# Late heads in the channel stage's memory, later key and value pieces, and two channel sequences in turns

## The chip, the cores and the metric

The kernel runs on all 8 NeuronCores of one Trainium2 chip. Each core has eight of the 64 sequences (512 tokens) and works on them alone. The metric is the device time of the slowest core in microseconds (us). A core has five engines: TensorE (PE, matmuls), VectorE (DVE), ScalarE (ACT), GpSimd (POOL), and SyncE (SP), whose queue issues the DMAs. The engines work through their own instruction streams strictly in order and wait for each other with semaphores.

## The reference, cut to what matters

Four residual layers on x (64 sequences x 64 tokens x 256 channels) with a context c of the same shape, all in float32. The helpers that split heads and the parts that the change doesn't touch are left out.

```
x = L0(x, c)            # cross-attention, 16 heads of 16, gated
x = L1(x, c)            # cross-attention, 16 heads of 16, then an MLP (gelu, 256 -> 1024 -> 256)
x = L2(x, c)            # attention over channels, below
x = L3(x, c, c)         # two wide cross-attentions (16 heads of 128), then an MLP

def L2(x_c, x_s):       # per sequence: 64 tokens as "channels" C, 256 features as positions T
    Mn = Wn @ inorm(x_c) + bn;  Mm = Wm @ inorm(x_s) + bm;  Ml = Wl @ x_s + bl
    A = softmax(einsum('bct,bcs->bts', Mn, Mm))
    return Wo @ einsum('bcs,bts->bct', Ml, A) + bo + x_c

def wide(x, c):         # h = layernorm(x); heads of 128, one learned key and value added
    q, k, v = h @ wq + bq, [c @ wk + bk, bias_k], [c @ wv + bv, bias_v]
    return x + (softmax(q k^T / sqrt(128)) v) @ wo + bo
```

## The kernel before, in words

A core's 512 tokens are four tiles of 128, and each tile holds two sequences, one in each half of the 128 partitions (`HALVES`). The stages follow one another: narrow attention (L0 and L1), `mlp0`, `channel` (L2), `wide0` and `wide1` (L3's first and second wide attention; the code counts them from 0), `mlp1`. Weights are split into a high and a low part of fp32r, and a product is three matmuls of such parts (`split_products`, L177). The order of the work is written out by hand: every engine's function for a stage loops over slots or gaps, and tables (`FILL`, `SPLIT`, `LATE`, L48 to L147) say at which step a piece of other work is put in.

**Key and value pieces.** While PE works on x, it also computes the keys and values of the wide stages from c. They come in 16 units (a pair of heads each; units 0 to 7 belong to `wide0`, 8 to 15 to `wide1`), four pieces a unit: two keys (a head each, read out by ACT, `read_key` L1027) and two values (half of the tokens each, read out by DVE, `read_value` L1336). `place_pieces` (L131 to L135) sets their steps; `key_or_value` (L516) issues one. A piece goes to `kv_bank`, or every second one around a stage's start to `turn_bank` (`IN_TURN_BANK`, L151), and waits until the piece before it in its bank is read (`wait_piece_read`). Piece 23 is the last of unit 5, and pieces 60 to 63 are unit 15, which heads 14 and 15 of `wide1` need.

**Channel stage.** For each of the eight sequences PE computes scores (`channel_score`, L786: two matmuls of 64x128 weights and 256 columns, into `score_banks[b % 2]`), DVE takes the maximum (L1556), ACT the exponent (L1189), DVE normalises (L1562, L1566), PE transposes (`channel_turn`, L797, into the one `turn_bank`), ACT reads that (L1197), and PE attends (`channel_attend`, L806: two matmuls of 128x64 weights and 256 columns into one half of a bank). Every matmul of float32 shows as two records. Slot s has the scores of sequence s, the pieces placed there, the transposition of s - 2 and the attention of s - 3; slot 3 has the query matmul of the second half of x (L782) as well, which needs DVE's scaled rows (L1371, slot 2, behind the maximum of sequence 2 and the normalisation of sequence 1). Two transpositions of normalised x (`turn_normal`, L477, L473) lead to `wide0`.

**Wide stages.** A gap (L921) has two heads a and a + 1: scores (L858), then the attention (L885) of the pair before, queries of the next pair (read out by ACT, L1220), transpositions (L871) of the normalised probabilities (POOL, L1809), and projections of the pair before (`wide_project`, L889, L905). Step 3 gap + 0, 1, 2 are three places for pieces in it; "turn", "late", "last" and "first" are places at the start of a stage ("first" lies between queries 0 and 1). A projection of a head falls into two halves of tokens of six matmuls each. In `wide1` the last eight heads are projected late, in halves, in the order of `LATE`:

```
LATE[7, "first"], LATE[7, "last"] = [(9, 0), (9, 1), (10, 0), (10, 1), (11, 0), (11, 1)], [(12, 0), (13, 0)]
```

(9, 0) is the first half of head 9; "first" of gap 7 stands ahead of its transpositions, "last" behind them. When the first halves of all heads are done, DVE adds them to x (L1631) and starts the statistics for `mlp1` (L1356 and on), up to `turn_normal("x5", 0)`. Late heads need memory of their own: `wide_head` (L318) puts heads 10 to 13 into `kv_hi`/`kv_lo`, which are free once the last piece is done, and 14 and 15 into `cT_hi`/`cT_lo`. ACT copies a head's high part (L1242), DVE its rest (L1622).

Of the kernel before, what the change touches and what calls it, by code (L numbers as in the profile page):

```python
# [7 lines left out]
P = 128  # L8
SEQS, SEQ, D = 64, 64, 256
KT = D // P  # L10
TOK = SEQS * SEQ // CORES
TILES = TOK // P
UNITS = TOK // SEQ
# [35 lines left out]
LATE[6, "first"], LATE[6, "last"] = [(8, 0)], [(8, 1)]  # L49
LATE[7, "first"], LATE[7, "last"] = [(9, 0), (9, 1), (10, 0), (10, 1), (11, 0), (11, 1)], [(12, 0), (13, 0)]  # L50
LATE[8, "first"], LATE[8, "last"] = [(12, 1), (13, 1)], [(14, 0), (15, 0), (14, 1), (15, 1)]
# [82 lines left out]
place_pieces(20, "wide0", ["turn", "turn", "late", "first", *range(3, 26), 26])  # L134
place_pieces(48, "wide1", ["turn", "turn", "late", "last", 2, 3, 5, 6, 8, 9, 11, 12, 13, 14, 15, 17])  # L135
# [23 lines left out]
assert all(PLACES.index(place) < PLACES.index(("wide1", 18)) for place in FILL)  # L159
# [41 lines left out]
def cross_attention_stack(nc, a, out):  # L201
    with ExitStack() as ctx:
# [48 lines left out]
        channel_key, channel_value = sbuf("channel_key", [P, 2, HALF_TILES, D]), sbuf("channel_value", [P, 2, HALF_TILES, CT, P])  # L251
        channel_probs, channel_probsT = sbuf("channel_probs", [P, CHANNEL_DEPTH, CT, D]), sbuf("channel_probsT", [P, 2, CT, D])
        channel_query = sbuf("channel_query", [P, 2, HALF_TILES, D])
# [64 lines left out]
        def wide_head(i, h):  # L318


            spare_at = h - (HEADS - DEFERRED + 2)
            if i == 0 or spare_at < 0:
                return head_hi[:, h % 2, :], head_lo[:, h % 2, :]
            if spare_at >= 2 * KV_SLOTS:
                return cT_hi[:, spare_at - 2 * KV_SLOTS, :], cT_lo[:, spare_at - 2 * KV_SLOTS, :]
            part = slice(spare_at % 2 * TOK, (spare_at % 2 + 1) * TOK)
            return kv_hi[:, spare_at // 2, part], kv_lo[:, spare_at // 2, part]
# [140 lines left out]
        def _(pe):  # L468
# [317 lines left out]
            def channel_score(b):  # L786
                u, t, s = b // 4, b // 2 % 2, HALVES[b % 2]
                pe.wait_ge(front_read[u], front_use(u, "query") + 1)
                wait_count(pe, c_exped, b - 1)
                if b == 0:  # L790
                    pe.wait_ge(activated, 2 * STEPS)
                for k in range(CT):
                    mm = pe.matmul(score_banks[b % 2][:, k * D:(k + 1) * D], channel_query[s, u, t, k * P:(k + 1) * P],  # L793
                                   channel_key[s, u, t, :], start=True, stop=True)
                mm.then_inc(c_scored, 1)
# [10 lines left out]
            def channel_attend(b):  # L806
                u, t, s = b // 4, b // 2, HALVES[b % 2]
                pe.wait_ge(c_turned_read, b + 1)
                pe.wait_ge(mlp_added, min(t, 1) + 1)
                wait_count(pe, c_added, t - 1)  # L810
                for k in range(CT):
                    mm = pe.matmul(channel_out_banks[t % 2][s, 0:D], channel_value[:, u, t % 2, k, s],  # L812
                                   channel_probsT[:, b % 2, k, :], start=(k == 0), stop=(k == CT - 1))
                mm.then_inc(c_attended, 1)

            def channel():
                for slot in range(UNITS + 3):
                    if slot < UNITS:
                        channel_score(slot)
# [4 lines left out]
                    fill("channel", slot)  # L824
                    if 2 <= slot < UNITS + 2:
                        channel_turn(slot - 2)
                    if slot >= 3:
                        channel_attend(slot - 3)
# [1138 lines left out]
```

## Time and profile before

| | us |
|---|---|
| three runs, median (lowest to highest) | 422.8 (422.02 to 423.32) |
| the profiled execution | 422.4 |
| its slowest core's span (core 0), and all cores | 420.6 (416.7 to 420.6) |
| mean granted TensorE clock, all cores | 0.983 to 0.988 of full speed |
| core 0 busy: PE, DVE, ACT, POOL | 390.3, 247.2, 234.0, 138.9 |

All numbers of the trace are of core 0, from the start of its span. The channel stage runs from 137.0 to 174.1, `wide0` from about 180 to 293, `wide1` from about 295 to 387, `mlp1` to the end. In a timeline row the first number is the start, the second the length from the first start to the last end, `xN` the number of records merged, and the bracket at the end the engine's idle time before it with what released it. Matmuls overlap their neighbours' tails, so the start of the next row tells how long PE was held.

### The profile page before, as it was taken

The numbers are of one execution on the slowest core, as the hardware profiler recorded it, in microseconds if no ns is written. First come the engines' busy times: TensorE is split into PE (matmuls) and PEld (weight loads), VectorE is DVE, ScalarE is ACT, GpSimd is POOL, SyncE is SP. The second block draws the span as 40 slices with busy tenths as digits, with TensorE's granted clock in tenths as the row PEclk, the third lists the DMA queues.
The fourth block names the chain that finished last, engine by engine and source line by source line (L and its number), as shares of the span: only waits on it lengthen the run. The fifth ranks groups of instructions, "written<-read, shape, count | busy, mean of one in ns | idle before, by whom it ended". The sixth has DMA issues, their size and how long they took to land.

```text
span 420.6 us, 9810 instructions; the slowest of 8 cores (416.7 to 420.6 us)
## 1 busy us (share of the span) xinstructions
PE 390.3 (93%) x3938; PEld 340.9 (81%) x3938; DVE 247.2 (59%) x533; ACT 234.0 (56%) x442; POOL 138.9 (33%) x183
## 2 busy tenths in 40 slices
PE   5598999998999999998999999999899999998797
PEld 4587898787899667587989989888679898887797
DVE  6677677594657455745624566348466453864742
ACT  2586744835686554648454554644474454654562
POOL 3284241752041400607640433425273410120300
PEclk9898999999999999999999999999999999999699
DMA  7748031140112310142403303322231011111001
GB/s 154 247 126 226 39 81 71 26 127 2 51 52 86 108 57 2 47 154 84 170 9 119 126 3 126 84 94 76 76 103 51 2 53 50 55 51 51 0 2 51
DMA packets 9997, 32.51 MB, mean 77 GB/s; under 512 B 1312, under 2 KB 3168, under 8 KB 9952
## 3 DMA queue, kind: packets, MB, share of 16 engines
q1 hardware_dynamic: 9952, 31.88, 24.4%
q8 instruction: 32, 0.52, 0.5%
q14 instruction: 13, 0.11, 0.1%
HBM read 30.31 MB, written 0.52 MB: 73 GB/s over the span
## 4 chain that ended last, share of the span: by engine, by line
PE 78%; DVE 8%; ACT 5%; issue 3%; DMA 3%; POOL 2%; SPq 1%; ACTq 0%; POOLq 0%; DVEq 0%
PE bank L489 39%; PE bank L905 9%; PE bank L738 5%; PE bank L858 4%; PE bank L635 3%; PE bank L885 3%; DMA x_norm<-in_xT 3%; PE bank L605 3%; PE bank L793 2%; PE bank L812 2%; PE bank L473 2%; PE bank L871 1%; PE bank L615 1%; DVE chain_lo L1328 1%; ACT chain_hi L1014 1%
## 5 line engine op out<-in xcount | busy, mean ns | idle before, releaser
L1809 POOL TENSOR_TENSOR probs_wide<-exp_wide,inv_sum 128x256 f32<-128x256 f32 x32 | 20.6, 646 | 96.4 <-DVE inv_sum L1615 96.4
L1328 DVE TENSOR_TENSOR chain_lo<-chain_raw,chain_hi 128x1024 fp32r<-128x1024 f32 x28 | 38.0, 1359 | 15.9 <-ACT chain_hi L1014 15.9
L1765 POOL TENSOR_TENSOR kv_lo<-kv_raw,kv_hi 128x256 fp32r<-128x256 f32 x44 | 36.6, 863 | 28.8 <-ACT kv_hi L1020 28.6
L489 PE MATMUL bank<-xT_hi,chain_hi 128*128 128x256 f32 (+1 forms) x148 | 40.7, 358 | 5.3 <-ACT q_wide L1220 1.9
L489 PE MATMUL bank<-xT_lo,chain_hi 128*128 128x256 f32 (+1 forms) x148 | 37.4, 335 | 0.5 <-DVE xT_lo L1385 0.2
L489 PE MATMUL bank<-xT_hi,chain_lo 128*128 128x256 f32 (+1 forms) x148 | 37.2, 334 | 0.0
L1220 ACT ACTIVATE q_wide<-bank,columns 128x512 f32<-128x512 f32 x32 | 22.0, 688 | 25.1 <-PE bank L489 23.6
L1603 DVE TENSOR_REDUCE row_max<-bank 128x4 f32<-128x260 f32 x32 | 13.3, 415 | 37.3 <-PE bank L858 37.3
L1742 POOL TENSOR_TENSOR rstd<-rstd,minus_half 128x2 f32<-128x2 f32 x14 | 10.2, 731 | 75.0 <-DVE rstd L1364 75.0
L1014 ACT ACTIVATE chain_hi<-chain_raw 128x1024 fp32r<-128x1024 f32 x28 | 29.4, 1049 | 7.1 <-DMA chain_raw<-in_chain 6.6
L489 PEld LDWEIGHTS bank<-xT_hi,chain_hi 128*128 128x128 f32 x148 | 24.1, 197 | 9.1 <-issue 7.8
L1226 ACT ACTIVATE exp_wide<-exp_wide 128x260 f32<-128x260 f32 x32 | 13.5, 422 | 32.0 <-DVE exp_wide L1606 31.7
L489 PE MATMUL bank<-kv_hi,cT_hi 128*128 128x256 f32 x128 | 27.2, 294 | 2.5 <-DVE late_store L1342 0.9
L489 PEld LDWEIGHTS bank<-xT_lo,chain_hi 128*128 128x128 f32 x148 | 25.6, 195 | 3.6 <-DVE xT_lo L1385 0.4
L489 PEld LDWEIGHTS bank<-xT_hi,chain_lo 128*128 128x128 f32 x148 | 25.8, 197 | 2.6
L1787 POOL TENSOR_TENSOR probs<-probs,row_max 128x512 f32<-128x512 f32 x16 | 17.7, 1107 | 28.0 <-DVE row_max L1437 28.0
L489 PE MATMUL bank<-kv_hi,cT_lo 128*128 128x256 f32 x128 | 25.7, 283 | 0.0
L489 PE MATMUL bank<-kv_lo,cT_hi 128*128 128x256 f32 x128 | 25.7, 282 | 0.0
L1622 DVE SCALAR_TENSOR_TENSOR head_lo<-bank,columns,head_hi 128x256 fp32r<-128x256 f32 x52 | 21.6, 477 | 6.2 <-ACT head_hi L1242 5.6
L489 PEld LDWEIGHTS bank<-kv_hi,cT_hi 128*128 128x128 f32 x128 | 20.2, 190 | 5.3 <-DVE late_store L1342 1.5
L489 PE MATMUL bank<-cT_hi,kv_hi 128*128 128x512 f32 x64 | 21.8, 421 | 0.0
L1165 ACT ACTIVATE hidden<-bank,columns 128x256 f32<-128x256 f32 x32 | 13.4, 469 | 14.2 <-PE bank L489 14.2
(198 smaller groups left out, 1042.6 us busy)
## 6 DMA issues: line engine op xcount, KB each, us to landing
chain_raw<-in_chain SPq DMA_DIRECT2D x28, 512.0 KB, 3.8
kv_raw<-in_kv SPq DMA_DIRECT2D x11, 768.0 KB, 4.7
contexts<-in_kv SPq DMA_DIRECT2D x5, 768.0 KB, 5.3
v_there<-v_here SPq DMA_DIRECT2D x8, 128.0 KB, 4.5
rows<-in_rows SPq DMA_DIRECT2D x1, 640.0 KB, 6.7
contexts<-in_ctx SPq DMA_DIRECT2D x2, 256.0 KB, 3.2
x_norm<-in_xT SPq DMA_DIRECT2D x1, 512.0 KB, 11.9
early_store<-in_ctxT SPq DMA_DIRECT2D x1, 512.0 KB, 13.8
```

The costliest lines, as they stand in the source:

```text
L489: mm = pe.matmul(to, stationary(left, k), moving(right, k), start=(n == 0 and k == 0), stop=(n == len(parts) - 1 and k == depth - 1))
L738: mm = pe.matmul(bank[:, first:first + D], left[:, at % HIDDEN_DEPTH, i * HALF + t * P:i * HALF + (t + 1) * P], right[:, (2 * j + i) % 4, ...
L858: mm = pe.matmul(score_banks[0][HALVES[t % 2], at:at + KEYS], q_wide[:, h % 2, t * P + j * SEQ:t * P + (j + 1) * SEQ], key_store(u)[:, h % ...
L905: mm = pe.matmul(wide_out_banks[s][:, u * D:(u + 1) * D], left[:, t * P:(t + 1) * P], right[:, h % 4, :], start=(h == 0 and u == 0 and k = ...
L1014: nc.scalar.activation(chain_hi[:, b % CHAIN_SLOTS, :], chain_raw[:, b % CHAIN_RAW, :], ACT.Identity).then_inc(chain_high, 1)
L1220: nc.scalar.activation(q_wide[:, h % 2, :], front[0][:, :], ACT.Identity, bias=col(f"bq_w{i}", h)).then_inc(front_read[0], 1)
L1226: nc.scalar.activation(here, here, ACT.Exp, scale=WIDE_SCALE).then_inc(w_exped, 1)
L1328: nc.vector.tensor_tensor(chain_lo[:, at, :], chain_raw[:, b % CHAIN_RAW, :], chain_hi[:, at, :].bitcast(F32), ALU.subtract).then_inc(chai ...
L1622: last = nc.vector.scalar_tensor_tensor(out=of_sequence(low, j), in0=bank.rearrange("p (t n) -> p t n", n=SEQ), scalar=col(f"bias_v_w{i}", ...
L1765: last = nc.gpsimd.tensor_tensor(kv_lo[:, at, part], raw_of(u)[:, part], kv_hi[:, at, part].bitcast(F32), ALU.subtract)
L1787: nc.gpsimd.tensor_tensor(probs[:, at, :, :], probs[:, at, :, :], top, ALU.subtract).then_inc(shifted, 1)
L1809: nc.gpsimd.tensor_tensor(probs_wide[:, h % 2, :, :], exp_wide[:, h % 2, :, 0:SEQ], inv, ALU.mult).then_inc(w_normed, 1)
```

## The change

- `LATE`: other gaps for the half projections of heads 8 to 15. Gap 6 has the first halves of 8 and 9, gap 7 the second halves of 8 and 9 and the first of 10 (ahead of the transpositions) and of 11, 12, 13 (behind them); gap 8 has the second halves of 10 and 11, the first of 14 and 15, and then the second halves of 12 to 15.
- Pieces: 23 goes from "first" to step 0 of `wide0`; 60 to 63 go from steps 13, 14, 15, 17 of `wide1` to 15, 17, 21, 22 (the two values into gap 7). The assertion that all pieces come before step 18 goes.
- Memory: the buffers of the channel stage are given back after it, and `spare_heads` (24 KB a partition, just as much) takes their place; heads 10 to 15 of `wide1` go there.
- Channel stage on PE: scores and attention are issued for the two sequences of a tile together, a matmul of the one half and a matmul of the other in turn (scores into the two score banks, attentions into the two halves of one bank). The pairs of scores stand in slots 0, 2, 4, 6, in 2 to 6 behind the pieces of the slot; the pairs of attentions in slots 4, 6, 8, 10, ahead of the slot's transposition. The other engines' code is the same.

```diff
-LATE[6, "first"], LATE[6, "last"] = [(8, 0)], [(8, 1)]
-LATE[7, "first"], LATE[7, "last"] = [(9, 0), (9, 1), (10, 0), (10, 1), (11, 0), (11, 1)], [(12, 0), (13, 0)]
-LATE[8, "first"], LATE[8, "last"] = [(12, 1), (13, 1)], [(14, 0), (15, 0), (14, 1), (15, 1)]
+LATE[6, "first"], LATE[6, "last"] = [(8, 0)], [(9, 0)]
+LATE[7, "first"], LATE[7, "last"] = [(8, 1), (9, 1), (10, 0)], [(11, 0), (12, 0), (13, 0)]
+LATE[8, "first"], LATE[8, "last"] = [(10, 1), (11, 1)], [(14, 0), (15, 0), (12, 1), (13, 1), (14, 1), (15, 1)]
...
-place_pieces(20, "wide0", ["turn", "turn", "late", "first", *range(3, 26), 26])
-place_pieces(48, "wide1", ["turn", "turn", "late", "last", 2, 3, 5, 6, 8, 9, 11, 12, 13, 14, 15, 17])
+place_pieces(20, "wide0", ["turn", "turn", "late", 0, *range(3, 26), 26])
+place_pieces(48, "wide1", ["turn", "turn", "late", "last", 2, 3, 5, 6, 8, 9, 11, 12, 15, 17, 21, 22])
...
-assert all(PLACES.index(place) < PLACES.index(("wide1", 18)) for place in FILL)
...
+        with ExitStack() as turn_of:
+            channel_key, channel_value = local("channel_key", 2, HALF_TILES, D), local("channel_value", 2, HALF_TILES, CT, P)
+            channel_probs, channel_probsT = local("channel_probs", CHANNEL_DEPTH, CT, D), local("channel_probsT", 2, CT, D)
+            channel_query = local("channel_query", 2, HALF_TILES, D)
+        spare_heads = sbuf("spare_heads", [P, 12, TOK], F32R)
...
-            if spare_at >= 2 * KV_SLOTS:
-                return cT_hi[:, spare_at - 2 * KV_SLOTS, :], cT_lo[:, spare_at - 2 * KV_SLOTS, :]
-            part = slice(spare_at % 2 * TOK, (spare_at % 2 + 1) * TOK)
-            return kv_hi[:, spare_at // 2, part], kv_lo[:, spare_at // 2, part]
+            if spare_at >= 6:
+                return cT_hi[:, spare_at - 6, :], cT_lo[:, spare_at - 6, :]
+            return spare_heads[:, 2 * spare_at, :], spare_heads[:, 2 * spare_at + 1, :]
...
-            def channel_score(b):
-                u, t, s = b // 4, b // 2 % 2, HALVES[b % 2]
+            def channel_scores(pair):
+
+                u, t = pair // 2, pair % 2
                 pe.wait_ge(front_read[u], front_use(u, "query") + 1)
-                wait_count(pe, c_exped, b - 1)
-                if b == 0:
+                wait_count(pe, c_exped, 2 * pair)
+                if pair == 0:
                     pe.wait_ge(activated, 2 * STEPS)
                 for k in range(CT):
-                    mm = pe.matmul(score_banks[b % 2][:, k * D:(k + 1) * D], channel_query[s, u, t, k * P:(k + 1) * P],
-                                   channel_key[s, u, t, :], start=True, stop=True)
-                mm.then_inc(c_scored, 1)
+                    for bank, s in zip(score_banks, HALVES):
+                        mm = pe.matmul(bank[:, k * D:(k + 1) * D], channel_query[s, u, t, k * P:(k + 1) * P],
+                                       channel_key[s, u, t, :], start=True, stop=True)
+                        if k == CT - 1:
+                            mm.then_inc(c_scored, 1)
...
-            def channel_attend(b):
-                u, t, s = b // 4, b // 2, HALVES[b % 2]
-                pe.wait_ge(c_turned_read, b + 1)
+            def channel_attend(t):
+
+                pe.wait_ge(c_turned_read, 2 * (t + 1))
                 pe.wait_ge(mlp_added, min(t, 1) + 1)
                 wait_count(pe, c_added, t - 1)
                 for k in range(CT):
-                    mm = pe.matmul(channel_out_banks[t % 2][s, 0:D], channel_value[:, u, t % 2, k, s],
-                                   channel_probsT[:, b % 2, k, :], start=(k == 0), stop=(k == CT - 1))
-                mm.then_inc(c_attended, 1)
+                    for half, s in enumerate(HALVES):
+                        mm = pe.matmul(channel_out_banks[t % 2][s, 0:D], channel_value[:, t // 2, t % 2, k, s],
+                                       channel_probsT[:, half, k, :], start=(k == 0), stop=(k == CT - 1))
+                        if k == CT - 1:
+                            mm.then_inc(c_attended, 1)
 
             def channel():
                 for slot in range(UNITS + 3):
-                    if slot < UNITS:
-                        channel_score(slot)
+                    if slot == 0:
+                        channel_scores(0)
                     if slot == 0:
                         mlp_step(0, 2 * STEPS + 1)
                     elif slot == 3:
                         channel_query_of(1)
                     fill("channel", slot)
+                    if slot in (2, 4, 6):
+                        channel_scores(slot // 2)
+                    if slot in (4, 6, 8, 10):
+                        channel_attend(slot // 2 - 2)
                     if 2 <= slot < UNITS + 2:
                         channel_turn(slot - 2)
-                    if slot >= 3:
-                        channel_attend(slot - 3)
                     if slot == 9:
                         turn_normal("x3", 0, x_norm)
```

## Rows read from the trace of the kernel before

**Rows 1.** The page: busy time of each engine; shares of the chain that ended last.

```profile
PE 390.3 (93%) x3938; PEld 340.9 (81%) x3938; DVE 247.2 (59%) x533; ACT 234.0 (56%) x442; POOL 138.9 (33%) x183
...
PE 78%; DVE 8%; ACT 5%; issue 3%; DMA 3%; POOL 2%; SPq 1%; ACTq 0%; POOLq 0%; DVEq 0%
```

**Rows 2.** Busy time by stretch: PE, PEld, DVE, ACT, POOL, then PE's granted clock, DMA share, GB/s.

```profile
150.42:174.11 23.69, 23.69 (x119) 15.35 (x119) 14.12 (x37) 13.60 (x34) 4.75 (x6) 1.00 0.00 1
...
387.61:392.43 4.82, 0.76 (x5) 0.45 (x5) 2.51 (x9) 1.65 (x3) 0.70 (x1) 0.78 0.00 0
...
392.43:397.21 4.78, 4.78 (x22) 4.78 (x23) 3.87 (x10) 1.81 (x4) 1.95 (x2) 0.51 0.00 0
```

**Rows 3.** Timeline of PE, channel stage: start, length, instructions, idle before and its releaser.

```profile
138.06 0.73 PE L489 MATMUL bank<-cT_hi,kv_hi 128*128 128x512 f32 x2
...
142.13 0.74 PE L489 MATMUL bank<-cT_hi,kv_hi 128*128 128x512 f32 x2
...
144.62 0.50 PE L489 MATMUL bank<-kv_hi,cT_hi 128*128 128x256 f32 x2 [0.81 <-ACT late_store L1031]
...
150.42 1.13 PE L782 MATMUL bank<-x_norm,channel_blocks 128*128 128x512 f32 x2
...
174.11 0.74 PE L489 MATMUL bank<-cT_hi,kv_hi 128*128 128x512 f32 x2
```

**Rows 4.** Timeline of DVE, ACT and POOL, channel stage.

```profile
147.40 0.69 DVE L1556 TENSOR_REDUCE row_max<-bank 128x2 f32<-128x512 f32 x1 [0.36 <-PE bank L793]
...
148.73 0.73 DVE L1371 TENSOR_SCALAR x_norm<-x,mean_var,rstd 128x256 f32<-128x256 f32 x2
...
149.38 0.68 DVE L1342 TENSOR_TENSOR late_store<-bank,kv_shift 128x512 f32<-128x512 f32 x1
...
149.47 0.60 ACT L1197 ACTIVATE channel_probsT<-bank 128x512 f32<-128x512 f32 x1 [0.33 <-PE bank L802]
...
170.05 3.98 POOL L1765 TENSOR_TENSOR kv_lo<-kv_raw,kv_hi 128x256 fp32r<-128x256 f32 x4 [1.02 <-ACT kv_hi L1020]
```

**Rows 5.** The chain that ended last, in order of time: start, length, what.

```profile
141.15 1.07 PE bank L793 x4
...
142.97 1.02 ACT channel_probs L1189 x4
...
153.38 1.01 PE bank L812 x4
...
374.90 4.45 PE bank L905 x36
```

**Rows 6.** Groups of PE instructions over the span: busy time, mean ns of one, idle before.

```profile
L635 PE MATMUL bank<-v_block,probsT 128*64 128x34 f32 x256 | 17.9, 225 | 0.7 <-issue 0.7
...
L858 PE MATMUL bank<-early_store,q_wide 128*64 128x65 f32 x288 | 13.1, 229 | 0.0
...
L885 PE MATMUL bank<-probsT_wide,early_store 64*64 64x64 f32 x576 | 10.5, 221 | 0.5 <-ACT probsT_wide L1233 0.5
```

**Rows 7.** Timeline of PE, starts of the two wide stages.

```profile
181.50 0.40 PE L489 MATMUL bank<-kv_hi,cT_hi 128*128 128x256 f32 x2
...
182.93 0.63 PE L489 MATMUL bank<-xT_hi,chain_hi 128*128 128x512 f32 x2
...
190.43 0.44 PE L871 MATMUL bank<-ident,probs_wide 128*128 128x128 f32 x2 [0.75 <-POOL probs_wide L1809]
...
297.71 0.70 PE L489 MATMUL bank<-xT_hi,chain_hi 128*128 128x512 f32 x2 [0.87 <-ACT q_wide L1220]
```

**Rows 8.** Timeline of DVE and PE, end of the second wide stage.

```profile
376.99 1.63 DVE L1622 SCALAR_TENSOR_TENSOR kv_lo<-bank,columns,kv_hi 128x256 fp32r<-128x256 f32 x4
...
381.14 1.16 PE L885 MATMUL bank<-probsT_wide,late_store 64*64 64x64 f32 x64
...
384.90 0.50 PE L905 MATMUL bank<-chain_hi,cT_lo 128*128 128x256 f32 x2 [0.49 <-DVE cT_lo L1622]
...
389.86 0.75 PE L473 MATMUL bank<-ident,x_norm 128*128 128x128 f32 x4 [2.25 <-DVE x_norm L1371]
```

More of the change, by code:

```diff
@@ L250, in cross_attention_stack @@
         late_store = sbuf("late_store", [P, STORE_UNITS - EARLY_UNITS, K_FLOATS + V_FLOATS])
-        channel_key, channel_value = sbuf("channel_key", [P, 2, HALF_TILES, D]), sbuf("channel_value", [P, 2, HALF_TILES, CT, P])
-        channel_probs, channel_probsT = sbuf("channel_probs", [P, CHANNEL_DEPTH, CT, D]), sbuf("channel_probsT", [P, 2, CT, D])
-        channel_query = sbuf("channel_query", [P, 2, HALF_TILES, D])
+        with ExitStack() as turn_of:
[3 more added lines that the diff above has]
+        spare_heads = sbuf("spare_heads", [P, 12, TOK], F32R)
         with ExitStack() as turn_of:
```

## The prediction

> **What bounds the kernel now.** I read the page first: TensorE (PE) is busy for 93% of the span and carries 78% of the chain that ended last [rows 1]. So the time moves only where PE is idle, or where PE work itself becomes shorter. The stretches come next [rows 2]: in the second half of the channel stage (150.42 to 174.11) PE is busy all 23.69 us, so there only shorter PE work helps. Between the last projection and the first expansion of the last MLP PE works 0.76 of 4.82 us, and in the 4.78 us after that its granted clock is 0.51, the lower level (1.2 GHz): the clock fell after that idle time. The timeline shows the channel stage [rows 3, 4], the chain gives the price of one score, one attention and one exponent [rows 5], and the timelines at the two ends of the wide stages [rows 7, 8] show the single waits. The sum is made against the profiled execution: 422.4 us with a core span of 420.6; the median of the runs is 422.8, 0.1% away. A measurement of this kernel can tell 0.3% (1.3 us) from no change.
>
> **Part 1, scores and attentions in turns on halves.** One sequence's scores cost PE 1.07 us and its attention 1.01 us [rows 5]. Both use half the array: 64 of 128 rows for the scores, 64 of 128 columns for the attention. The change lets the two sequences of a tile alternate, matmul by matmul. Whether alternating halves run side by side is what the sum hangs on. The trace has no such pair of 256 columns, but near relatives [rows 6]: L635 (34 columns, always the same half of the columns for 16 records on end) takes 17.9 us / 256 = 70 ns a record; L858, with the same 128x64 weights and nearly twice the columns (65), but changing halves every second instruction, takes 13.1 / 288 = 45 ns; L885, on all four quarters in turn, 10.5 / 576 = 18 ns for 64 columns. At the rate of one score (1.07 us for 4 records of 256 columns, 1.05 ns a column) 64 columns would cost 67 ns one after the other, so L885 runs some 3.7 at a time. Bounds: a pair costs as much as one alone (1.05) or twice that (2.1). I take 1.2 for a pair of scores and 1.15 for a pair of attentions, near the lower end, because L885 is the nearer row. On the attentions the Trainium skill speaks against this: "TensorE: Matmul & The Clock Gate" (Part 3, the mechanism) says that a weight load overlaps running matmuls only where the row groups differ, and the two column halves share all rows. By that rule the attentions would stay at 2.0 a pair; L858 against L635 says otherwise.
>
> The dependencies eat most of it. I follow them with the durations of [rows 3 to 5].
>
> *Up to the second query.* The first pair of scores ends 0.15 later than the one score did. Pieces 13, 14 and 15 now stand ahead of the second pair in the one accumulation bank. Before, a score filled the read of piece 14 (0.68 on VectorE, DVE, [rows 4]); now PE waits 0.85 there. DVE's maximum of sequence 2 (L1556) waits for the pair behind piece 15, and behind it in DVE's queue stand the normalisation and the scaled rows of x for the second half, which the query's matmul (L782) needs: 147.40 to 149.46 [rows 4], 2.06 us. So PE goes: pair to 138.21, piece 12 and the contraction 3.02 (138.06 to 142.13, less a score), piece 13 with its read 2.25 (2.49 less what the earlier exponent gives back), piece 14 1.5, its read 0.85, piece 15 1.5, pair 1.2, then 0.1 + 2.06 + 0.1 for DVE: 150.9, against 150.42 now [rows 3]. Four scores are done by then in both kernels: 0.5 us later, with some 1.7 us of PE idle ahead of the query, a new wait.
>
> *From there to the last attention.* Removed: four scores become two pairs, 4.28 - 2.4 = 1.9; eight attentions become four pairs, 8.08 - 4.6 = 3.5. New PE idle: ahead of the third pair 0.4 (read of piece 15, maximum, exponent 1.02 and the query's read pass in line, 3.1 us, against 2.7 of PE work); ahead of piece 18 0.5 (ScalarE, ACT, reads piece 17 only after exponent 5, which waits through DVE for the first attention pair); ahead of piece 19 0.6 (DVE reads piece 18 after a maximum and a normalisation, 0.69 + 0.64 + 0.68 with handovers 2.3, against an attention pair and a transposition, 1.7); ahead of the third attention pair 0.8 and ahead of transposition 7 0.8 (ACT's 0.60 read of the only transposition bank with its two handovers, which another sequence's attention covered until now); ahead of the last pair 0.5 (that read now stands behind ACT's copy of a chain block, of which the turning of x covers half). Sum 3.6. So this half gains 5.4 - 3.6 = 1.8, and the stage ends 1.8 - 0.5 = **1.3 us** earlier, near 172.8. Piece 20 could start there: POOL's low part of its weights, 3.98 us until 174.03 [rows 4], starts behind ACT's copy, which comes some 1.5 us earlier too. It is next in line and caps the part at about 2. Bounds with pairs at 1.05 and 2.1: -2 and +5.
>
> **Part 2, piece 23 from "first" to step 0.** In the first wide stage this piece covers ACT's read of query 0 ahead of query 1 (1.43 us, 181.50 to 182.93). Without it PE idles 0.87 there, as the second wide stage shows, which has no such piece [rows 7]. The piece goes behind score 1, ahead of query 3, and fills the 0.75 wait at 190.43. Everything up to score 1 comes 0.56 earlier, and the normalised head 1 with it; ACT, in line until its read of the transposition, follows 0.47 earlier. **-0.45**; bounds 0 (ACT late) and -0.9. That piece 23 leaves the turn bank costs nothing: its predecessor there is read long before.
>
> **Part 3, pieces 60 to 63 and half projections.** Two pieces (2 x 1.43) leave gap 4, gap 5 holds two keys instead of two values, and gap 7 takes the two values and gives away two half projections (0.74 each, 4.45 us for six, [rows 5]). Until score 15 all comes 2.86 earlier; DVE's and ACT's chains there are shorter than PE's work. In gap 7 piece 63 shares the bank with 62, whose read stands on DVE behind the rests of heads 12 and 13 (1.63 from 376.99, [rows 8], 2.86 earlier: until 375.76). The read ends at 376.45. PE is there at 375.7 (score 15 over at 374.90 - 2.86, [rows 5], then piece 62 and three halves, 3.7): 0.8 idle with the handover, a new wait. Then piece 63, the transpositions (0.4) and three halves, 4.1, and the attention of heads 14 and 15 starts at 380.65 instead of 381.14 [rows 8]: **-0.5**. From there the way to x's first half is the same (head rests with the 0.49 wait, last two first halves, addition, statistics). That four half projections follow instead of two covers 1.4 of the 2.25 us wait ahead of 389.86; the wait shrinks but its end does not move. Bounds: 0 (DVE later still) and -1.4 (the read of 62 in time). The new memory for late heads costs nothing: the instructions are the same, only addresses change, and no engine waits on it. No DMA is moved; the two key reads that move to gap 5 fit between ACT's queries.
>
> **Part 4, the clock after the last wide stage.** Now 4.06 of 4.82 us are idle and 4.78 us of work follow at 0.51, which costs 2.4 us [rows 2]. After the change 1.4 less is idle, and the clock may fall later, for a shorter time, or not at all. Nothing in the trace tells which; bounds 0 and -2.4. I take -0.4, as the remaining 2.8 us idle in 3.5 is still most of that stretch.
>
> Sum: -1.3 - 0.45 - 0.5 - 0.4 = -2.65, so 422.4 becomes **419.7 us**.
>
> **The rivals.**
> *A. The halves do not overlap.* Pairs cost 2.1 and 2.0; the stage has seven of the eight added 0.9 on its path, 6.3 us more than above. For it: no row shows pairs of 256 columns, and their weight loads may bind. Against: [rows 6]. Time 419.7 + 6.3 = 426.0, slower. It decides from about 1.55 us a pair (2.65 / 7.5 above my price), where the gain is gone. Chance 0.08.
> *B. Only the scores overlap.* Attentions stay at 2.0: three to four pairs x 0.85 = 3 us on the path. 422.7, no change. This is what the skill's rule on weight loads would give. Chance 0.10.
> *C. The waits are longer than I count.* Packing works, but DVE and ACT, in strict order, bind in the channel stage: each of six new idles 0.3 longer, 1.8 in all. 421.5 to 422.5, at the border of no change. For it: the new waits make up most of what is freed. Chance 0.17.
> *D. The clock stays up* behind the last wide stage on the slowest core: -2.4 in place of -0.4. 417.7. For it: PE's idle time there is a third shorter. Chance 0.17.
> That moving the half projections does nothing is in C.
>
> **How the numbers follow.** My forecast (418.6 to 421.3) has 0.48, D 0.17, C 0.17, B 0.10, A 0.08. Faster than 421.5: forecast, D and a part of C, 0.70; within 0.3%: the rest of C and B, 0.20; slower: A and a tail of B, 0.10. The range goes from 417.0 (D with pairs near 1.05) to 423.2 (B with late waits) and leaves A and the tails out.
>
> **What would show it.** In the profile after: a pair of L793 or L812 (8 records) in 1.1 to 1.3 us; PE idle of 1.5 to 2 us ahead of the second L782, ended by DVE's x_norm; the stage's end near 172.8; a wait of 0.9 for q_wide ahead of query 1 in the first wide stage and none of 0.75 ahead of its first transposition; a wait of about 0.8 on late_store or early_store (L1342) inside gap 7; the idle ahead of the last-but-one L473 near 1 us. I am wrong if a pair takes 2 us, if the second query comes earlier than 150, or if the kernel takes over 423.2.

## The result, and the profile after

The changed kernel takes 419.25 us (median of 4 runs, 419.0 to 419.51), the kernel before 422.63 beside it (422.02 to 423.32): ratio 0.992, 95% interval 0.990 to 0.994. That is 3.4 us faster, where 2.65 was predicted. Medians and ranges, here and below, leave out the executions in which some cores were granted only 0.82 to 0.93 of the full clock on the mean (431 to 463 us). The profiled execution took 419.25, with a span of 417.3 on core 2, from which the rows of this section come (the kernel before was shown on core 0, span 420.6). The channel stage begins at 137.35 here and at 137.01 there; so I also give distances from the first score's start, which agree on all eight cores within 0.25 us ahead of the last MLP. A row of the table stands for the start of the first matmul named, except where it says end.

| from the first score to | before, core 0 | after, core 2 | gain of the step |
|---|---|---|---|
| the second query (L782) | 13.41 | 13.77 | -0.36 |
| the end of the last attention | 37.10 | 34.56 | 2.90 |
| the first attention of `wide0` | 55.01 | 52.21 | 0.26 |
| the end of head 14's attention (start of its last record) | 244.61 | 241.29 | 0.52 |
| the turn of x for `mlp1`, second half | 263.30 | 259.54 | 0.44 |

The page (busy time of the engines, shares of the chain), against [rows 1]: PE loses 5.4 us of busy time and 5% of the chain, and DVE takes 4% of it.

```profile
PE 384.9 (92%) x3938; PEld 338.1 (81%) x3938; DVE 247.7 (59%) x533; ACT 233.5 (56%) x442; POOL 139.2 (33%) x183
...
PE 73%; DVE 12%; ACT 6%; issue 4%; DMA 2%; POOL 2%; SPq 0%; ACTq 0%; DVEq 0%; POOLq 0%
```

Busy time by stretch (columns as in [rows 2]; PE first, the granted clock third from the end): from the second query to the end of the last attention, then as much time on both sides of the first expansion of the last MLP as [rows 2] shows.

```profile
151.12:171.91 20.79, 17.84 (x119) 12.25 (x119) 14.59 (x38) 13.38 (x35) 4.70 (x6) 1.00 0.00 1
384.54:389.37 4.83, 2.18 (x17) 1.77 (x17) 2.62 (x9) 1.65 (x3) 0.70 (x1) 1.00 0.00 0
389.37:394.16 4.79, 4.79 (x26) 4.62 (x27) 3.88 (x10) 2.47 (x5) 1.94 (x2) 0.65 0.00 0
```

The stretch that was 23.69 us of unbroken PE work is 20.79 with 17.84 of work: 5.85 us of work gone, 2.95 of idle time come in. At the end PE idles 2.65 instead of 4.06 us ahead of the expansion, and the clock behind it is 0.65 instead of 0.51.

PE's timeline of the channel stage, against [rows 3]:

```profile
137.35 1.14 PE L795 MATMUL bank<-channel_key,channel_query 64*128 64x256 f32 x8
138.42 0.73 PE L489 MATMUL bank<-cT_hi,kv_hi 128*128 128x512 f32 x2
...
146.22 0.50 PE L489 MATMUL bank<-kv_hi,cT_hi 128*128 128x256 f32 x2 [0.85 <-DVE late_store L1349]
...
151.12 1.12 PE L782 MATMUL bank<-x_norm,channel_blocks 128*128 128x512 f32 x2 [1.56 <-DVE x_norm L1378]
...
153.99 1.14 PE L795 MATMUL bank<-channel_key,channel_query 64*128 64x256 f32 x8
155.06 1.08 PE L816 MATMUL bank<-channel_probsT,channel_value 128*64 128x256 f32 x8
156.07 0.66 PE L805 MATMUL bank<-ident,channel_probs 128*128 128x128 f32 x4
...
159.25 0.50 PE L489 MATMUL bank<-kv_hi,cT_hi 128*128 128x256 f32 x2 [0.69 <-ACT late_store L1038]
...
164.11 0.50 PE L489 MATMUL bank<-kv_hi,cT_hi 128*128 128x256 f32 x2 [0.49 <-DVE late_store L1349]
...
166.93 1.08 PE L816 MATMUL bank<-channel_probsT,channel_value 128*64 128x256 f32 x8 [0.69 <-ACT channel_probsT L1204]
...
169.38 0.63 PE L805 MATMUL bank<-ident,channel_probs 128*128 128x128 f32 x4 [0.78 <-ACT channel_probsT L1204]
170.31 0.66 PE L473 MATMUL bank<-ident,x_norm 128*128 128x128 f32 x4 [0.30 <-DVE x_norm L1378]
170.90 1.08 PE L816 MATMUL bank<-channel_probsT,channel_value 128*64 128x256 f32 x8
171.91 0.74 PE L489 MATMUL bank<-cT_hi,kv_hi 128*128 128x512 f32 x2
```

Read the starts: eight records of scores hold PE from 137.35 to 138.42, 1.07 us, and eight of attentions from 155.06 to 156.07, 1.01 us. A pair costs what one cost [rows 5]. The brackets are the bill: 0.85 and 1.56 up to the second query, and behind it 0.69, 0.49, 0.69, 0.78 and 0.30, which add up to the 2.95 above.

The starts of `wide0` and the end of `wide1`, also on PE, against [rows 7, 8]:

```profile
180.38 0.70 PE L489 MATMUL bank<-xT_hi,chain_hi 128*128 128x512 f32 x2 [0.87 <-ACT q_wide L1227]
...
188.02 0.60 PE L878 MATMUL bank<-ident,probs_wide 128*128 128x128 f32 x4
...
189.56 1.16 PE L892 MATMUL bank<-probsT_wide,early_store 64*64 64x64 f32 x64 [0.28 <-ACT probsT_wide L1240]
...
374.00 0.50 PE L489 MATMUL bank<-kv_hi,cT_hi 128*128 128x256 f32 x2 [0.63 <-DVE late_store L1349]
...
386.90 0.66 PE L473 MATMUL bank<-ident,x_norm 128*128 128x128 f32 x4 [0.84 <-DVE x_norm L1378]
```

The wait of 0.75 ahead of the first transposition of `wide0` is gone, and 0.87 stands ahead of query 1. Piece 63 waits 0.63 for the read of piece 62, and the turn of x waits 0.84 instead of 2.25.

### The profile page after: what moved, and what is told of

The parts are those of the page before. It is cut to its first block, busy times and chain, and to the rows that moved or that the text cites. A ratio compares the mean times of both kernels' runs of the same rounds, so it can differ in the third digit from the quotient of the medians.

```text
span 417.3 us, 9803 instructions; the slowest of 8 cores (412.9 to 417.3 us)
## 1 busy us (share of the span) xinstructions
PE 384.9 (92%) x3938; PEld 338.1 (81%) x3938; DVE 247.7 (59%) x533; ACT 233.5 (56%) x442; POOL 139.2 (33%) x183
## 4 chain that ended last, share of the span: by engine, by line
PE 73%; DVE 12%; ACT 6%; issue 4%; DMA 2%; POOL 2%; SPq 0%; ACTq 0%; DVEq 0%; POOLq 0%
PE bank L489 38%; PE bank L912 8%; PE bank L738 5%; PE bank L865 4%; PE bank L635 4%; PE bank L892 3%; PE bank L605 3%; DMA mask_bytes<-in_mask 2%; PE bank L473 2%; PE bank L615 1%; PE bank L878 1%; DVE x_norm L1378 1%; PE bank L795 1%; DVE chain_lo L1335 1%; DVE stats L1363 1%
## 5 line engine op out<-in xcount | busy, mean ns | idle before, releaser
L1772 POOL TENSOR_TENSOR kv_lo<-kv_raw,kv_hi 128x256 fp32r<-128x256 f32 x44 | 35.5, 838 | 29.0 <-ACT kv_hi L1027 28.8
L1349 DVE TENSOR_TENSOR early_store<-bank,kv_shift 128x512 f32<-128x512 f32 x18 | 12.4, 688 | 14.8 <-PE bank L489 14.8
```

The lines of the kernel that those rows point to most:

```text
L1772: last = nc.gpsimd.tensor_tensor(kv_lo[:, at, part], raw_of(u)[:, part], kv_hi[:, at, part].bitcast(F32), ALU.subtract)
```

## The experiments

Each run is compared with the kernel before on the same chip (medians there 422.23 for the first four kernels, 422.52 for the next four, 422.15 for the last three). "The stage" is the distance from the first score's start to that of the last attention's last record: 36.80 before, 34.25 after.

### Must the halves alternate? One part undone at a time

**Halves in line.** The two matmuls of one half are issued, then the two of the other:

```diff
-for k in range(CT):
-    for bank, s in zip(score_banks, HALVES):
+for bank, s in zip(score_banks, HALVES):
+    for k in range(CT):
```

and the same two lines for the attention.

> The changed kernel, but a pair's two matmuls of the one half are issued one after the other and then those of the other half; slots and waits stay. My theory (the halves run side by side): a pair of scores goes from 1.07 us to 2.1, a pair of attentions from 1.01 to 2.0; of the eight surcharges some 6.7 us lie on the path (the second pair of scores is hidden, as the maximum of its first half starts at the same time; 0.5 of the second attention pair fills a wait). First score to last attention 34.25 -> 40.9 us, time 424.5 to 427. Rival (the gain comes from fewer switches between shapes of the array and from the new order, not from overlap): pairs stay under 1.4 us and the time under 421.

Measured: 419.15 (418.13 to 420.26), the stage 34.25 as in the changed kernel. My theory, that the halves must alternate to run side by side, falls: a pair issued in line holds PE for 1.07 us (scores) and 1.02 (attentions).

```profile
153.75 1.14 PE L795 MATMUL bank<-channel_key,channel_query 64*128 64x256 f32 x8
154.82 1.09 PE L816 MATMUL bank<-channel_probsT,channel_value 128*64 128x256 f32 x8
155.84 0.66 PE L805 MATMUL bank<-ident,channel_probs 128*128 128x128 f32 x4
```

Time and pairs are those of the rival, whose reason (no overlap at all) is tried further below. Busy time by stretch of this kernel's first pair of scores, on core 2 (PE, weight loads, clock; the last two columns are the DMA's):

```profile
137.09:137.40 0.31, 0.31 (x2) 0.31 (x4) 1.00 1.99 304
137.40:137.62 0.22, 0.22 (x4) 0.20 (x2) 1.00 0.43 168
```

The same stretches of one score alone, in the kernel before (on core 2):

```profile
133.25:133.56 0.31, 0.31 (x1) 0.29 (x2) 1.00 1.01 410
133.56:133.78 0.22, 0.22 (x2) 0.19 (x1) 1.00 0.73 298
```

One score has one record running in its first 0.31 us; the pair in line has two, though the program has the rest of the first half ahead of the second. So the second half does not wait for the end of the first.

**Channel stage undone** (order and code of the kernel before there; the rest as changed).

> The changed kernel with the channel stage of before (slots and single sequences), all else changed. Theory: the channel stage gives 2.55 of the gain, so first score to last attention is 36.8 us again and the time 421.8 (421.2 to 422.4). Rival (the stage's gain is lost later, for instance at the first wide stage's start, and the tail gives most): 419.2 to 420.5.

Measured: 421.07 (419.69 to 422.25), ratio 0.997 (0.995 to 0.999), a little under the range expected. The stage is 36.81, and on core 0 `wide0`'s first attention comes 0.28 and the attention of heads 14 and 15 0.80 earlier than before. So, on the trace, the two wide parts are worth 0.28 and 0.52, and the channel stage the other 2.55.

**Second wide stage undone** (`LATE` and pieces 60 to 63 as before).

> The changed kernel with the late half projections and pieces 60 to 63 of before; spare_heads, the channel stage and piece 23 stay changed. Theory: heads 14 and 15 are attended 0.5 later, PE's wait for x_norm grows from 0.84 to 2.25 us, and the lower clock lasts longer on some cores: 420.2 (419.7 to 420.8). Rival (the part gives nothing): 419.25, within 0.3. Rival (the clock alone gives most of it): over 421.

Measured: 419.54 (418.71 to 420.51), ratio 0.993 (0.991 to 0.995): under the range expected, and too near to the changed kernel's 419.25 for the time to decide. The trace does: the end of head 14's attention is at 241.7 to 241.8 over the cores instead of 241.1 to 241.3, and PE's wait ahead of the turn of x is 2.25 us again.

**Piece 23 back to "first".**

```diff
-place_pieces(20, "wide0", ["turn", "turn", "late", 0, *range(3, 26), 26])
+place_pieces(20, "wide0", ["turn", "turn", "late", "first", *range(3, 26), 26])
```

> The changed kernel with piece 23 back between queries 0 and 1. Theory: the wait of 0.87 for query 0's read goes, one of about 0.75 for the normalised head 1 comes back, and the first wide attention starts 0.30 later, measured from the first channel score (52.2 -> 52.5): 419.55, not to be told from 419.25 by time alone. Rival (the move is worth the 0.45 that I had predicted, or nothing): 52.65 or 52.2.

Measured: 419.18 (417.77 to 419.95), no difference that the time shows; the first attention of `wide0` at 52.5 instead of 52.2 on all cores. So this part is worth 0.3.

### What the overlap itself is worth

In the run with the halves in line nothing stood between them. Now one added matmul of the whole array does (identity, 32 columns), into columns that hold nothing needed at that time; the control has the same matmuls ahead of both halves:

```diff
 for bank, s in zip(score_banks, HALVES):
+    if s.start:
+        pe.matmul(score_banks[1][:, 0:32], ident[:, :], ident[:, 0:32], start=True, stop=True)
     for k in range(CT):
```

The attention has the same, into the columns behind its own.

> The changed kernel with one added matmul of the whole array (identity, 32 columns) between the two halves of each pair of scores and of attentions; each half's two matmuls stand together. The run with the halves in line showed that they need not alternate. My theory now: the second half starts beside the first because nothing stands between them; a matmul of the whole array has to wait for the first half and the second half for it. Then a pair (L795, L816) takes 2.1 us and more instead of 1.07 and 1.01, the stretch from the first score to the last attention grows from 34.25 to about 40.5 us (39.5 to 42; some of the waits take up a part), and the time is 425.5 (424 to 427.5). Rival: each half's own line of work goes on past the full matmul, or the gain of the channel stage comes from the new order of pieces, maxima and exponents and not from the overlap: pairs at most 1.4 us, stretch under 36, time 419.5 to 421.

> Control for the run before: the same added matmuls in the same number, but ahead of both halves of a pair. The price of the added matmuls alone: 0.1 to 0.2 us each, eight of them, partly inside waits. Stretch from the first score to the last attention 34.8 to 35.6 us, time 419.8 to 420.8; pairs stay at 1.07 and 1.01. If the pair is longer here too, the added matmul itself and not its place is the cost.

Measured: parted 426.95 (426.24 to 427.27), ratio 1.009 (1.007 to 1.012), stage 42.52; ahead 420.19 (418.41 to 422.69), ratio 0.995 (0.993 to 0.997), stage 35.45. PE's timeline on core 6, parted:

```profile
155.67 1.13 PE L797 MATMUL bank<-channel_key,channel_query 64*128 64x256 f32 x4
156.72 1.08 PE L820 MATMUL bank<-channel_probsT,channel_value 128*64 128x256 f32 x4
157.73 0.41 PE L818 MATMUL bank<-ident 128*128 128x32 f32 x2
158.07 1.08 PE L820 MATMUL bank<-channel_probsT,channel_value 128*64 128x256 f32 x4
159.08 0.66 PE L807 MATMUL bank<-ident,channel_probs 128*128 128x128 f32 x4
```

and the control:

```profile
157.04 0.41 PE L815 MATMUL bank<-ident 128*128 128x32 f32 x2
157.38 1.09 PE L818 MATMUL bank<-channel_probsT,channel_value 128*64 128x256 f32 x8
158.40 0.66 PE L806 MATMUL bank<-ident,channel_probs 128*128 128x128 f32 x4
```

With the same added work, a pair of attentions takes 1.02 us behind the whole-array matmul and 2.36 around it (156.72 to 159.08, of it 0.34 the added one). The overlap is worth 7.07 us of the stage and 6.8 us of time. Without it the new order would be slower than the kernel before: this is rival A of the prediction, brought about by an edit. Whether a matmul on half the array between the two would part them as well was not tried.

### Do the new waits cost what the rows say?

The read of piece 14 (0.85) and the 1.56 ahead of the second query come from the order in slot 2. Here the second pair of scores goes ahead of piece 15; in a second kernel piece 19 also goes from slot 7 to slot 8.

```diff
                     fill("channel", slot)
-                    if slot in (2, 4, 6):
+                    if slot in (4, 6):
                         channel_scores(slot // 2)
```

with `if slot == 2: channel_scores(1)` ahead of the pieces of the slot, and

```diff
-place_pieces(13, "channel", [1, 1, 2, 3, 5, 6, 7])
+place_pieces(13, "channel", [1, 1, 2, 3, 5, 6, 8])
```

> The changed kernel with the second pair of scores ahead of piece 15 in slot 2, as the single score stood before. Theory (the new wait ahead of the second query comes from that order: the maximum of sequence 2 stands in DVE's queue ahead of the scaled rows): the query's wait of 1.56 us and the wait of 0.85 for the read of piece 14 go, the query comes 2.5 earlier, the third pair 2.2 earlier; first score to last attention 32.05, time 417.0 (416.4 to 417.7). Rival (other queues bind behind it: ACT's exponents, or POOL's low part ahead of piece 20): a gain under 1 us, 418.3 or more.

> As the run with the second pair of scores first, and piece 19 in slot 8 in place of 7, so that it covers ACT's read of transposition 5 and not DVE's read of piece 18. Theory: the waits of 0.49 and 0.69 go, one of some 0.4 ahead of transposition 5 comes: 0.7 to 0.9 less than that run, 416.2 (415.5 to 416.9). Rival (DVE's later read of piece 19 delays the turning of x or piece 20): no gain against that run.

Measured: 416.99 (415.24 to 417.89), ratio 0.986 (0.983 to 0.990), stage 31.71; and 415.46 (415.08 to 416.57), ratio 0.984 (0.981 to 0.986), stage 31.25. The second has the lowest median of this study. Its PE timeline, on core 2, with the first score at 134.69:

```profile
142.63 1.13 PE L795 MATMUL bank<-channel_key,channel_query 64*128 64x256 f32 x8
143.69 0.51 PE L489 MATMUL bank<-kv_hi,cT_hi 128*128 128x256 f32 x2
...
145.91 1.12 PE L782 MATMUL bank<-x_norm,channel_blocks 128*128 128x512 f32 x2
```

The pair now fills the read of piece 14 (no bracket ahead of piece 15), DVE's chain runs beside piece 15, and the query follows with no wait, 11.22 us after the first score instead of 13.77. Moving piece 19 takes 0.46 off the stage, less than the 0.7 to 0.9 expected: the waits of 0.50 and 0.69 go, but 0.81 ahead of transposition 5, where 0.4 was expected, and 0.17 ahead of the third attention pair come in their place.

**Four places for the transposed probabilities**, on top of this version, with each attention pair behind the transposition of its slot.

```diff
-channel_probs, channel_probsT = local("channel_probs", CHANNEL_DEPTH, CT, D), local("channel_probsT", 2, CT, D)
-channel_query = local("channel_query", 2, HALF_TILES, D)
+channel_query, channel_probs = local("channel_query", 2, HALF_TILES, D), local("channel_probs", CHANNEL_DEPTH, CT, D)
+channel_probsT = local("channel_probsT", 4, CT, D)
...
-wait_count(act, c_attended, b - 1)
+wait_count(act, c_attended, b - 3)
```

> The best version so far (second pair of scores ahead of piece 15, piece 19 a slot later) with four instead of two places for the transposed probabilities, and each attention pair behind the transposition of its slot instead of ahead of it. Theory: the waits of 0.81 and 0.78 us ahead of transpositions 5 and 7 and of 0.17 ahead of the third attention pair are ScalarE's read of the one transposition bank with nothing beside it; now an attention pair (1.01) stands there. Stretch from the first score to the last attention 31.25 to about 29.9 us (29.5 to 30.6), time about 414.2 (413.5 to 415.0). Rival: that read itself waits for something else (the exponents and copies ahead of it on ScalarE, or VectorE's normalisation), so that the wait only moves: stretch 31 to 31.5, time 415.2 to 415.9.

Measured: 416.07 (414.84 to 416.39), stage 31.12, and the first wide score 0.24 later than without it: the rival holds by the stage (its range is 31 to 31.5), and the time lies 0.2 above its range. PE's timeline, on core 1, and ScalarE's behind it:

```profile
160.37 1.08 PE L816 MATMUL bank<-channel_probsT,channel_value 128*64 128x256 f32 x8
162.26 0.63 PE L805 MATMUL bank<-ident,channel_probs 128*128 128x128 f32 x4 [0.81 <-ACT channel_probsT L1206]
...
164.87 0.66 PE L805 MATMUL bank<-ident,channel_probs 128*128 128x128 f32 x4 [0.55 <-DVE channel_probs L1575]
```

```profile
160.61 0.47 ACT L1198 ACTIVATE channel_probs<-bank,row_max 128x256 f32<-128x256 f32 x1 [3.07 <-DVE row_max L1565]
...
161.52 0.59 ACT L1206 ACTIVATE channel_probsT<-bank 128x512 f32<-128x512 f32 x1
```

The 0.81 us is still there: the read stands on ScalarE behind the exponents of the next pair, which start when DVE's maximum is done, not behind the attention. Where that wait is gone, another takes its place (DVE's normalisation, 0.55).

### What the clock is worth

Three and seven added matmuls of the whole array (identity, 128 columns, into the free turn bank) stand ahead of and behind the turn of x's first half for `mlp1`, where PE idles and the granted clock falls soon after. `keep_busy(n)` issues n of them.

```diff
+                    keep_busy(3)
...
+                    keep_busy(7)
```

> The changed kernel with 3 added matmuls of 128x128 (float32, the identity by itself, into the free turn bank, read by nobody) ahead of the transpositions of x's first half before the last MLP, and 7 behind them: 0.21 us each, inside PE's idle 0.84 and 1.82 us. Theory (the idle time lets the clock fall, and 3.4 us at the lower level cost about 1.6): the granted clock stays at full speed there, first to last expansion 1.6 shorter, 417.7 (417.2 to 418.3). Rival (such work does not hold the clock, or the fall has another cause): 419.25, or later by what the matmuls delay.

Measured: 419.18 (417.54 to 420.12), ratio 0.992 (0.989 to 0.995), as the changed kernel; the gain expected did not come. Yet the clock did what it should: 1.00 in this stretch on all eight cores. Busy time by stretch on core 2, the second one from the first expansion to the first contraction:

```profile
384.87:388.35 3.48, 3.05 (x27) 2.70 (x25) 1.94 (x4) 1.65 (x3) 0.17 (x1) 1.00 0.00 0
388.35:394.15 5.80, 4.77 (x36) 4.41 (x37) 4.89 (x12) 3.81 (x8) 2.61 (x3) 1.00 0.01 3
```

and PE's timeline at that contraction:

```profile
392.72 0.40 PE L489 MATMUL bank<-xT_lo,chain_hi 128*128 128x256 f32 x2
394.15 0.36 PE L738 MATMUL bank<-chain_hi,hidden_hi 128*128 128x256 f32 x1 [1.04 <-DVE hidden_lo L1533]
```

Counted from the turn of x (385.87 here, 386.90 in the changed kernel), the expansions end 1.5 us sooner, and then PE waits 1.04 for DVE, whose low part of the hidden layer stands behind the statistics and scaled rows of x's second half. In the changed kernel this matmul follows with no wait. The second half of x is turned, in the kernel before (core 0), after (core 2) and here, at

```profile
400.31 0.60 PE L473 MATMUL bank<-ident,x_norm 128*128 128x128 f32 x4
396.89 0.60 PE L473 MATMUL bank<-ident,x_norm 128*128 128x128 f32 x4
395.64 0.60 PE L473 MATMUL bank<-ident,x_norm 128*128 128x128 f32 x4
```

From one turn of x to the other that is 10.45, 9.99 and 9.77 us: the whole low stretch cost 0.68 on that core before, not the 2.4 that the work at half the clock suggests.

**All three** (scores first, piece 19 later, clock kept up):

> Second pair of scores first, piece 19 in slot 8, and the added matmuls of the run that keeps PE busy. Theory: the gains add up, 419.25 - 3.0 - 1.6 = 414.6 (413.8 to 415.5). Rival (only the channel stage's part holds): 416.2.

Measured: 415.77 (415.48 to 417.15), ratio 0.985 (0.983 to 0.988): no more than without the added matmuls.

## Why the prediction held, and where its terms were off

The direction, the mechanism (halves side by side) and the range held. Part 3 came as predicted, and so did the size of Part 4, though with a stake that I had wrong. Part 1 is about twice as large as its term, and Part 2 smaller by 0.2. That the time lies within 0.5 us of the forecast is in part luck: on the profiled cores the parts add up to 3.76 instead of 2.65, and the median shows 3.4 of it.

1. **Pairs of halves (Part 1): overlap held, price too high.** I took 1.2 and 1.15 us for a pair; it is 1.07 and 1.01, the lower bound. The nearer row was indeed L885 [rows 6], but not because its quarters alternate: the halves in line overlap as well. The parted halves and their control show that the overlap carries the stage.
2. **Up to the second query: the waits right, the sum helped by luck.** 0.5 later was predicted (the terms as written add up to 150.8, 0.4 later), 0.36 came. The wait of 0.85 for piece 14 is there to the hundredth, and PE idles 1.56 ahead of the query (1.7 predicted), until DVE's scaled rows are there. But the two pairs are 0.26 shorter than their price, and pieces 13 to 15 with their waits 0.4 longer (6.50 from 141.34 to 147.84, against 6.1).
3. **From there to the last attention: 1.8 predicted, 2.90 measured.** By the stretches above, 0.45 of the missing 1.1 is work (17.84 against 23.69 - 5.4 = 18.29: the cheaper pairs, less some restarts behind waits) and 0.65 is idle time (2.95 against 3.6). 0.69, 0.49, 0.69 and 0.78 stand where 0.5, 0.6, 0.8 and 0.8 were put. Ahead of the third pair of scores (0.4 predicted) there is none: ACT has read the query 2.77 us after the query's start (3.1 predicted), and PE has 2.87 of work beside it (2.7 predicted). Ahead of the last attention pair (0.5) there is none either, as PE waits 0.30 ahead of the turn of x, which was not foreseen, and ACT's read ends beside that turn. The step that failed is this sum of idle times, besides the price of the pairs: two of its six terms did not come, and one came that it lacked. With it fails the forecast of the stage's end (172.8 on core 0 by -1.3; it came 2.54 earlier).
4. **Part 2: 0.45 predicted, 0.26 to 0.29 measured** (the profile, piece 23 put back). The waits moved as said, but score 1 comes 0.25 earlier behind the stage's end (12.53 against 12.78) and not 0.56: the wait of 0.87 begins when query 0's last matmul is out (179.00 + 0.50), 0.16 behind the point at which piece 23 used to start, and the first matmuls of query 1 hold PE for 0.54 behind the wait instead of 0.47. From score 1 to the first attention, which waits 0.28 for ScalarE's read, it is as long as before (5.12 and 5.13).
5. **Part 3: 0.5 predicted, 0.52 measured** (0.5 also where this part alone is undone). The wait for the read of 62 is 0.63 (0.8 predicted), and that ahead of the turn of x 0.84 ("near 1").
6. **Part 4, the clock: 0.4 predicted, 0.44 between the profiled cores, but for a stake that I had wrong.** The bound of 2.4 counted PE's longer work and not what stands beside it. With no low stretch at all the trace gains 0.2 more. On five of the eight cores of before the low stretch was twice as long as on the other three, and in the profile after it is the short one everywhere. In these profiles the new order makes the long one rarer and does not rule it out: with the old end of `wide1` (the kernel before and the run with this part undone) 9 of 16 cores show it, in the nine profiles with the new end and no matmuls added there 5 of 72 do, and there the turns of x lie 10.9 to 11.0 us apart instead of 9.8 to 10.0.
7. **The rivals.** A did not happen, and its price was near: 6.3 us above my forecast, and 6.8 measured between parted and adjacent halves. B did not happen: a pair of attentions takes 1.01 us (155.06 to 156.07). The rule behind it, of the Trainium skill ("TensorE: Matmul & The Clock Gate", Part 3, the mechanism), is that weight loads overlap running matmuls only where the row groups differ. This case's trace does not agree: the two column halves share all rows, and a pair takes no longer than one did. That attentions would stay at 2.0 was my reading of the rule. C is refuted, since the idle time came out shorter. D's premise was brought about by added matmuls, and its price was wrong: 2.0 us assumed beyond the forecast, 0.2 measured in the trace and nothing in the time.

What stays open: the median gained 3.4 us, the distance to the second turn of x 3.76 on the profiled cores and about 3.2 on those cores of before whose clock was low for the shorter time; how the cores combine into the slowest of eight was not tried by itself, and neither was the new memory of the late heads.

## What to carry to other kernels

In these runs matmuls that use half the array (rows or columns) ran side by side when nothing of the whole array stood between them; put the two of a tile next to each other, and don't trouble about alternating them. What this frees is soon met by the engines that feed PE: look for the next wait in each slot and move a piece of independent work into it, which here gave as much again as the change (ratio 0.984 against 0.992). Before paying for the clock, ask which engine ends the stretch: work at half the clock that another engine covers costs little.

## What the runs showed of the hardware

- Two halves overlap although the program has them one behind the other: in line and in turns, a pair takes 1.07 us. In the in-line kernel two matmul records run in the first 0.31 us, while one half alone starts its second one only after that. One matmul of the whole array between the halves ends the overlap (2.36 us). The Trainium skill ("TensorE: Matmul & The Clock Gate", Part 3, the mechanism) says that matmuls start and end strictly in program order; the in-line pair does not agree, since its second half starts beside the first and the pair takes no longer than one.
- A matmul of 32 columns on the whole array holds PE for 0.34 us between half-array matmuls (157.73 to 158.07), where the 128-column transpositions take 0.11 each (x4 from 156.07 to 156.49 after the change).
- The low clock (0.51 over 4.78 us, the lower level of 1.2 GHz) cost 0.68 us on core 0 of the kernel before, by the distance between the turns of x (10.45 against 9.77 at 1.00), though PE's work in that stretch was some 2.4 us longer for it (an estimate from these two numbers).
